# Query product ahead of a gather, and a context split ahead of a reduction, in steps 1 and 2 of a windowed cross-attention kernel

## The chip, the cores and the metric

The kernel runs on one core of a Trainium2 chip. The metric is device time in microseconds, lower is better. Engines of the core: TensorE (PE, with PEld for its weight loads), VectorE (DVE), ScalarE (ACT), GpSimd (POOL) and SyncE (SP, which here only issues DMAs). They run their own instruction lists and meet at semaphores.

## The reference

Tokens x (8 batches of 512 tokens, 256 features) attend to a context of the same shape, each token only to the three context rows around its index. The indices lie in 0 to 63.

```python
q = split(rmsnorm(x_tokens, gamma_q) @ Wq.T)          # 16 heads of 16 features
kn = rmsnorm(ctx, gamma_kv)
k = split(kn @ Wk.T)
v = split(kn @ Wv.T)
mask = (jnp.abs(ctx_pos - ctx_index_per_token[:, :, None]) <= 1)[:, None]
scores = jnp.einsum('bhqd,bhkd->bhqk', q, k) / math.sqrt(hd)
w = jnp.square(jax.nn.relu(scores))
w = jnp.where(mask, w, 0.0)
denom = jnp.maximum(w.sum(-1, keepdims=True), EPS_DEN)
out = jnp.einsum('bhqk,bhkd->bhqd', w / denom, v)
return x_tokens + out @ Wo.T
```

## The kernel before

**Tiling.** The 4096 tokens are 32 tiles of 128, taken in 16 pairs; a pair g has tiles s = 0 and 1, and is called a step. Since all indices lie below 64, a batch u needs only 66 context rows: `kv_project(u)` multiplies them with Wk and Wv into `kv_ps`, ACT and DVE split the result into a high and a low part, and SP's DMAs place it in `table`. Four tiles (two steps) use one batch's table.

**A step g.** `query(g)` is 12 matmuls into `q_ps` (L1341), `query_copy(g)` brings it to `q_sb` (ACT L678). `keys(g, s)` and `values(g, s)` gather the three context rows of each token by a one-hot matmul, three each (L1391), into `k_ps` and `v_ps`. `product(g, s)` (DVE L1041) multiplies gathered keys with the query, `reduce(g)` (DVE L1049) sums to scores, `rectify(g)` (ACT L684, L688) makes squared weights, `weights(g)` (DVE L1014, L1020, L1025, L1031) normalizes them to `w_sb`. `values_copy(g, s)` (ACT L695) brings `v_ps` to `v_sb`, `weigh(g)` (POOL L509) multiplies values and weights, `transpose_sum(g)` (PE L1418), `attention_high` and `attention_low` (ACT L711, DVE L1061), and `project_out(g)` (PE L1341 into `o_ps`) end it. Each of `k_ps` and `v_ps` holds one tile: `keys` waits until the tile before has been multiplied, `values` until it has been copied.

**Splits.** High and low parts are made in pairs too: `columns_high` (ACT L664) and `columns_low` (POOL L499) for the token columns, `context_high(u)` (ACT L626) and `context_low(u, u)` (DVE L960, a subtraction of two tensors in SBUF) for a batch's context. `context_low(u, u)` is what `kv_project(u)` waits for. `square_tokens` (ACT L704), `ctx_variance` (DVE L946), `ctx_sqrt` (ACT L606), `norms[0]` (DVE L996) and `context_root_square` (ACT L631) are parts of the norms.

**Order.** Each engine's order is written out by hand in the code: steps 0 to 2 line by line, steps 3 to 15 in a loop. There is no scheduler. The waits on which the change bears are these:

```python
def query(g):
    pe.wait_ge(cols_split, g + 1)
    if g >= 1:
        pe.wait_ge(pair_q, g)
    if g >= 2:
        pe.wait_ge(pair_w, g - 1)
def values_copy(g, s):
    act.wait_ge(tile_v, 2 * g + s + 1)
def weigh(g):
    pool.wait_ge(tile_v_copied, 2 * g + 2)
    pool.wait_ge(pair_w, g + 1)
```

Of the kernel before, what the change touches and what calls it, by code (L numbers as in the profile page):

```python
# [17 lines left out]
B, S, D, H = 8, 512, 256, 16  # L18
# [16 lines left out]
AHEAD = 2  # L35
# [6 lines left out]
def is_first(n):  # L42
    return isinstance(n, int) and n == 0
# [33 lines left out]
def window_attention(nc, x_rows, x_cols, ctx_rows, ctx_cols, idx_cols, idx_all, gammas, wq, wkv, wo, out):  # L77
    with ExitStack() as stack:
# [517 lines left out]
        def _(act):  # L596
# [7 lines left out]
            def ctx_sqrt(g, slots):  # L604
                act.wait_ge(ctx_var, g + 1)
                nc.scalar.activation(c_root[:, slots], c_var[:, slots], ACT.Sqrt).then_inc(ctx_root, 1)  # L606
# [13 lines left out]
            def near():  # L620
# [8 lines left out]
                def context_root_square(g, slots):  # L629
                    act.wait_ge(rms_step, 4 * g + 1)  # L630
                    nc.scalar.activation(norm_ps[g][:, 0, 0:slots.stop - slots.start], c_r0[:, slots],  # L631
                                         ACT.Square).then_inc(rms_step, 1)
# [41 lines left out]
                def query_copy(g):  # L674
                    act.wait_ge(q_done, g + 1)
                    if g >= 2:
                        act.wait_ge(tile_prod, 2 * (g - 1))
                    nc.scalar.activation(q_sb[:, g % 2, :], q_ps[:, :], ACT.Copy).then_inc(pair_q, 1)  # L678

                def rectify(g):  # L680
                    act.wait_ge(scored, g + 1)
                    if g + 1 < NP:
                        act.wait_ge(pair_q, g + 2)
                    nc.scalar.activation(rect_ps, score[:, g % 2, :], ACT.Relu).then_inc(rectified, 1)  # L684
                    act.wait_ge(rectified, g + 1)
                    if g >= 1:
                        act.wait_ge(pair_w, g)
                    nc.scalar.activation(w_raw[:, :], rect_ps, ACT.Square).then_inc(squared, 1)  # L688

                def values_copy(g, s):  # L690
                    n = WIN * D
                    act.wait_ge(tile_v, 2 * g + s + 1)
                    if g >= 2:
                        act.wait_ge(pair_wv, g - 1)
                    nc.scalar.activation(v_sb[:, g % 2, s * n:(s + 1) * n], v_win[:, 0:n], ACT.Copy).then_inc(tile_v_copied, 1)  # L695

                def square_tokens(g, s):
                    t = 2 * g + s
                    act.wait_ge(x_loaded, 16 * (g // 2 + 1))
                    if t > 0:  # L700
                        act.wait_ge(x_squared, t)
                    if g >= 2:
                        act.wait_ge(bounded, g - 1)
                    nc.scalar.activation(x_sq[:, :], x_sb[:, t, :], ACT.Square, scale=SQ_SCALE,  # L704
                                         accum_out=x_ss[:, g % 2, s:s + 1]).then_inc(x_squared, 1)
# [60 lines left out]
                make_onehot(1)  # L766
                values_copy(0, 1)
                square_tokens(1, 0)
                values_copy(1, 0)
                ctx_sqrt(1, slice(AHEAD, B))  # L770
                square_tokens(1, 1)
                query_copy(2)
                rectify(1)
                values_copy(1, 1)
                context_root_square(1, slice(AHEAD, B))

                columns_high(4)
                values_copy(2, 0)
# [39 lines left out]
            def other():  # L818
# [83 lines left out]
                for t in range(NT - LAG, NT):  # L902
                    attention_high(t, t, a_bank(t))

            either(act, near, other)

        @block.vector
        def _(dve):
# [34 lines left out]
            def ctx_variance(g, slots, sums):  # L943
                if not is_first(g):
                    dve.wait_ge(ctx_rms, g)
                nc.vector.tensor_scalar(c_var[:, slots], sums, 1.0 / D, EPS_RMS, ALU.mult, ALU.add).then_inc(ctx_var, 1)  # L946
# [11 lines left out]
            def context_low(u, slot):  # L958
                dve.wait_ge(cT_high, u)
                nc.vector.tensor_tensor(cT_hl[:, 1, :, :].rearrange("p k r -> p (k r)"), cT[:, slot, :],  # L960
                                        cT_hl[:, 0, :, :].rearrange("p k r -> p (k r)").bitcast(F32),
                                        ALU.subtract).then_inc(cT_split, 1)
# [6 lines left out]
            def near():  # L969
# [77 lines left out]
                def reduce(g):  # L1047
                    dve.wait_ge(tile_prod, 2 * g + 2)
                    nc.vector.tensor_reduce(score[:, g % 2, :],  # L1049
                                            prod[:, :, :].rearrange("p s n -> p (s n)").rearrange("p (a d) -> p a d", d=HD),  # L1050
                                            AX.X, ALU.add).then_inc(scored, 1)
# [90 lines left out]
                product(1, 1)  # L1142
                dve.wait_ge(squares_summed, 2)
                ctx_variance(1, slice(AHEAD, B), o_ps[0:ROWS, AHEAD:B])
                reduce(1)
                norms[0]()
                context_low(2, 2)

                product(2, 0)
                weights(1)  # L1150
# [38 lines left out]
            def other():  # L1189
# [129 lines left out]
                residual(NT - 1)  # L1319

            either(dve, near, other)

        @block.tensor
        def _(pe):
# [12 lines left out]
            def project(to, columns, weights_hl, which=range(len(PARTS))):  # L1337
                for n in which:
                    x, y = PARTS[n]
                    for k in range(KC):  # L1340
                        last = nc.tensor.matmul(to, columns[:, x, k, :], weights_hl[:, y, k, :],  # L1341
                                                start=(n == 0 and k == 0), stop=(n == len(PARTS) - 1 and k == KC - 1))
                return last

            def near():
# [26 lines left out]
                def kv_project(u):  # L1372
                    pe.wait_ge(cT_split, u)
                    if u >= 2:
                        pe.wait_ge(lo_ready, u)
                        pe.wait_ge(onehot_made, u if u <= 3 else u - 1)
                    project(kv_ps[0:ROWS, :], cT_hl, wkv_hl).then_inc(kv_ready, 1)
# [7 lines that stand above are left out]
                    for s in range(2):  # L1385
                        last = project(q_ps[:, s * D:(s + 1) * D], xT_hl[:, g % 2, :, s], wq_hl)
                    last.then_inc(q_done, 1)

                def gather(b, i, to, at, done):
                    for j in range(WIN):  # L1390
                        last = nc.tensor.matmul(to[:, j * D:(j + 1) * D], onehot_near[:, b % 2, i * P:(i + 1) * P],  # L1391
                                                table[:, b, j, at:at + D], start=True, stop=True)
                    last.then_inc(done, 1)

                def keys(g, s):
                    t = 2 * g + s
                    b, i = t // TPB, t % TPB
                    if i == 0:
                        pe.wait_ge(onehot_made, b + 1)
                        if b == 0:  # L1400
                            pe.wait_ge(first_k_low, WIN)
                        else:
                            pe.wait_ge(table_loaded, 32 * WIN * b)
                    if t > 0:
                        pe.wait_ge(tile_prod, t)
                    gather(b, i, k_win, 0, tile_k)

                def values(g, s):
                    t = 2 * g + s
                    if t > 0:  # L1410
                        pe.wait_ge(tile_v_copied, t)
                    gather(t // TPB, t % TPB, v_win, D, tile_v)
# [63 lines left out]
                spread(1)  # L1476
                values(0, 1)
                keys(1, 1)
                values(1, 0)
                query(2)  # L1480
                values(1, 1)

                pe.wait_ge(ident_ready, 1)
                keys(2, 0)
                kv_project(2)
                keys(2, 1)
                values(2, 0)
                transpose_sum(0)
# [34 lines left out]
            def other():  # L1523
# [63 lines left out]
                for t in range(NT - LAG, NT):  # L1587
                    if t + 1 < NT:
                        transpose_sum(t + 1, t + 1, a_bank(t + 1))
                    project_out(t, t, o_bank(t))  # L1590

            either(pe, near, other)

# [37 lines left out]
```

## Time and profile before

| what | us |
|---|---|
| median of three runs | 130.24 |
| the three runs | 128.73, 130.24, 130.94 |
| the profiled execution's own time | 128.75 |
| its span, first to last instruction | 127.0 |
| PE busy | 118.1 (93%) |
| DVE busy | 103.7 (82%) |
| ACT busy | 97.4 (77%) |
| POOL busy | 87.0 (68%) |

The difference of 1.75 us between the profiled execution's time and its span lies outside the first and last instruction.
### The profile page before, as it was taken

How to read it: one execution, taken by the hardware profiler on the slowest of the kernel's cores; microseconds unless marked ns; L12 is line 12 of the kernel's file. 1: busy time of each engine (PE TensorE's matmuls, PEld its weight loads, DVE VectorE, ACT ScalarE, POOL GpSimd, SP SyncE). 2: the span in 40 equal slices, each digit the busy share in tenths (PEclk: the TensorE clock that was granted, in tenths of full speed). 3: DMA queues.
4: the chain of work that ended last, by engine and by line, in shares of the span. 5: the costliest groups of instructions: out<-in, count | busy, mean ns of one | idle time of the engine just before them, and what ended most of it. 6: DMA issues, size and time to landing. Idle time of an engine off the chain costs nothing.

```text
span 127.0 us, 2815 instructions
## 1 busy us (share of the span) xinstructions
PE 118.1 (93%) x926; PEld 111.1 (87%) x926; DVE 103.7 (82%) x192; ACT 97.4 (77%) x240; POOL 87.0 (68%) x62
## 2 busy tenths in 40 slices
PE   6977999799999999999999999999999999997970
PEld 6867988669998989998999899989999999996860
DVE  3797689996996979987997889796979788899650
ACT  4467769878997979897989799878988989673400
POOL 5007590949196694989598959895989894949800
PEclk9999999999999999999999999999999999999996
DMA  3896334873761897727771678267790202020243
GB/s 68 224 369 189 87 86 106 223 251 114 264 161 48 199 254 251 195 97 255 210 217 68 200 244 208 96 178 252 199 356 21 83 0 83 5 83 0 83 165 101
DMA packets 11237, 19.98 MB, mean 157 GB/s; under 512 B 1728, under 2 KB 3008, under 8 KB 11216
## 3 DMA queue, kind: packets, MB, share of 16 engines
q1 hardware_dynamic: 10896, 19.31, 50.1%
q10 hardware_dynamic: 320, 0.43, 1.2%
q8 instruction: 9, 0.15, 0.5%
q14 instruction: 12, 0.10, 0.2%
HBM read 10.03 MB, written 4.19 MB: 112 GB/s over the span
## 4 chain that ended last, share of the span: by engine, by line
PE 70%; DVE 10%; issue 8%; SPq 5%; DMA 3%; ACT 1%; DVEq 0%
PE o_ps L1341 16%; PE q_ps L1341 15%; PE a_ps L1418 13%; PE v_ps L1391 8%; PE k_ps L1391 7%; PE kv_ps L1341 7%; DMA xT<-x_cols 3%; DVE score L1049 3%; PE k_ps L1418 1%; SPq L376 1%; PE kv_ps L1370 1%; DVE prod L1041 1%; DVE q_ps L1025 1%; DVE wv L1076 1%; DVE score L1056 1%
## 5 line engine op out<-in xcount | busy, mean ns | idle before, releaser
L509 POOL TENSOR_TENSOR wv<-v_sb,w_sb 128x1536 f32<-128x1536 f32 x14 | 39.5, 2820 | 2.5 <-DVE w_sb L1031 1.9
L499 POOL TENSOR_TENSOR xT_hl<-xT,xT_hl 128x512 fp32r<-128x512 f32 x16 | 20.8, 1297 | 27.9 <-ACT xT_hl L664 27.9
L1041 DVE TENSOR_TENSOR prod<-k_ps,q_sb 128x768 f32<-128x768 f32 x32 | 30.6, 956 | 6.7 <-PE k_ps L1391 4.7
L1341 PE MATMUL q_ps<-wq_hl,xT_hl 128*128 128x256 f32 x192 | 26.1, 284 | 0.6 <-POOL xT_hl L499 0.6
L695 ACT ACTIVATE v_sb<-v_ps 128x768 f32<-128x768 f32 x31 | 25.2, 814 | 1.3 <-PE v_ps L1391 1.1
L1049 DVE TENSOR_REDUCE score<-prod 128x96 f32<-128x1536 f32 x15 | 26.2, 1744 | 0.0
L1341 PEld LDWEIGHTS q_ps<-wq_hl,xT_hl 128*128 128x128 f32 x192 | 24.5, 188 | 1.4 <-issue 0.9
L1341 PE MATMUL o_ps<-wo_hl,aT_hl 128*128 128x256 f32 x180 | 24.3, 283 | 0.0
L1341 PEld LDWEIGHTS o_ps<-wo_hl,aT_hl 128*128 128x128 f32 x180 | 22.9, 188 | 0.7
L1418 PE MATMUL a_ps<-ident,wv 128*128 128x128 f32 x168 | 20.6, 272 | 0.0
L1418 PEld LDWEIGHTS a_ps<-ident,wv 128*128 128x128 f32 x168 | 18.7, 140 | 0.0
L1391 PE MATMUL v_ps<-table,onehot 128*128 128x256 f32 x96 | 17.4, 289 | 0.9 <-ACT v_sb L695 0.8
L539 POOL TENSOR_TENSOR x_sb<-o_sb,x_sb 128x512 f32<-128x512 f32 x14 | 18.0, 1287 | 0.0
L1391 PE MATMUL k_ps<-table,onehot 128*128 128x256 f32 x96 | 17.7, 293 | 0.0
L1391 PEld LDWEIGHTS v_ps<-table,onehot 128*128 128x128 f32 x96 | 13.5, 188 | 1.5 <-ACT v_sb L695 1.4
L1391 PEld LDWEIGHTS k_ps<-table,onehot 128*128 128x128 f32 x96 | 13.6, 189 | 0.3
L704 ACT ACTIVATE x_sq<-x_sb 128x256 f32<-128x256 f32 x32 | 13.3, 415 | 0.1
L678 ACT ACTIVATE q_sb<-q_ps 128x512 f32<-128x512 f32 x16 | 9.6, 597 | 4.9 <-PE q_ps L1341 4.8
L1341 PE MATMUL kv_ps<-wkv_hl,cT_hl 128*66 128x512 f32 x42 | 10.9, 395 | 0.3 <-DVE cT_hl L960 0.3
L664 ACT ACTIVATE xT_hl<-xT 128x512 fp32r<-128x512 f32 x16 | 10.0, 626 | 1.1 <-DMA xT<-x_cols 1.1
L1061 DVE TENSOR_TENSOR aT_hl<-a_ps,aT_hl 128x512 fp32r<-128x512 f32 x14 | 9.5, 681 | 0.8 <-ACT aT_hl L711 0.8
L724 ACT ACTIVATE o_sb<-o_ps 128x512 f32<-128x512 f32 x14 | 8.4, 597 | 1.7 <-PE o_ps L1341 1.2
(123 smaller groups left out, 150.5 us busy)
## 6 DMA issues: line engine op xcount, KB each, us to landing
xT<-x_cols SPq DMA_DIRECT2D x16, 256.0 KB, 3.1
x_sb<-x_rows SPq DMA_DIRECT2D x8, 512.0 KB, 4.4
out<-x_sb SPq DMA_DIRECT2D x15, 256.0 KB, 3.1
table<-kv_hi SPq DMA_DIRECT2D x21, 128.0 KB, 2.5
table<-kv_lo SPq DMA_DIRECT2D x21, 128.0 KB, 2.4
cT<-ctx_cols SPq DMA_DIRECT2D x1, 396.0 KB, 7.1
o_sb<-wkv ACTq DMA_DIRECT2D x1, 256.0 KB, 3.0
o_sb<-wkv SPq DMA_DIRECT2D x1, 256.0 KB, 4.6
```

What stands on the lines that cost most here:

```text
L499: nc.gpsimd.tensor_tensor(xT_hl[:, g % 2, 1].rearrange("p s k t -> p (s k t)"), xT[:, g % 2].rearrange("p s k t -> p (s k t)"), xT_hl[:, g ...
L509: nc.gpsimd.tensor_tensor(wv[:, g % 2, :].rearrange("p (a d) -> p a d", d=HD), v_sb[:, g % 2, :].rearrange("p (a d) -> p a d", d=HD), w_sb ...
L539: nc.gpsimd.tensor_tensor(rows, o_sb[:, g % 2, :], rows, ALU.add).then_inc(pair_res, 1)
L664: nc.scalar.activation(xT_hl[:, g % 2, 0].rearrange("p s k t -> p (s k t)"), xT[:, g % 2].rearrange("p s k t -> p (s k t)"), ACT.Copy).the ...
L678: nc.scalar.activation(q_sb[:, g % 2, :], q_ps[:, :], ACT.Copy).then_inc(pair_q, 1)
L695: nc.scalar.activation(v_sb[:, g % 2, s * n:(s + 1) * n], v_win[:, 0:n], ACT.Copy).then_inc(tile_v_copied, 1)
L704: nc.scalar.activation(x_sq[:, :], x_sb[:, t, :], ACT.Square, scale=SQ_SCALE, accum_out=x_ss[:, g % 2, s:s + 1]).then_inc(x_squared, 1)
L1041: nc.vector.tensor_tensor(prod[:, s, :].rearrange("p (j d) -> p j d", j=WIN), k_win[:, 0:WIN * D].rearrange("p (j d) -> p j d", j=WIN), q_ ...
L1049: nc.vector.tensor_reduce(score[:, g % 2, :], prod[:, :, :].rearrange("p s n -> p (s n)").rearrange("p (a d) -> p a d", d=HD), AX.X, ALU.a ...
L1341: last = nc.tensor.matmul(to, columns[:, x, k, :], weights_hl[:, y, k, :], start=(n == 0 and k == 0), stop=(n == len(PARTS) - 1 and k == K ...
L1391: last = nc.tensor.matmul(to[:, j * D:(j + 1) * D], onehot_near[:, b % 2, i * P:(i + 1) * P], table[:, b, j, at:at + D], start=True, stop= ...
L1418: last = nc.tensor.matmul(to[:, k * P:(k + 1) * P], wv[:, slot, at + j * D + k * P:at + j * D + (k + 1) * P], ident[:, :], start=(j == 0), ...
```

## The change

The code of steps 1 and 2 is written in another order on three engines. No instruction is added or removed, and none changes its shape. POOL and SP keep their lists.

```diff
@@ ACT @@
                 square_tokens(1, 0)
+                ctx_sqrt(1, slice(AHEAD, B))
+                query_copy(2)
                 values_copy(1, 0)
-                ctx_sqrt(1, slice(AHEAD, B))
                 square_tokens(1, 1)
-                query_copy(2)
                 rectify(1)
+                context_root_square(1, slice(AHEAD, B))
                 values_copy(1, 1)
-                context_root_square(1, slice(AHEAD, B))
@@ DVE @@
                 ctx_variance(1, slice(AHEAD, B), o_ps[0:ROWS, AHEAD:B])
+                context_low(2, 2)
                 reduce(1)
                 norms[0]()
-                context_low(2, 2)
@@ PE @@
                 keys(1, 1)
+                query(2)
                 values(1, 0)
-                query(2)
-                values(1, 1)

                 pe.wait_ge(ident_ready, 1)
                 keys(2, 0)
                 kv_project(2)
+                values(1, 1)
                 keys(2, 1)
```

PE in step 1, before. The rows are `keys(1, 1)`, `values(1, 0)`, `query(2)`, `values(1, 1)`, `keys(2, 0)`, `kv_project(2)`, `keys(2, 1)`, `values(2, 0)`:

```order
L1391 MATMUL k_ps<-table,onehot 128x256 x3
L1391 MATMUL v_ps<-table,onehot 128x256 x3
L1341 MATMUL q_ps<-wq_hl,xT_hl 128x256 x12
L1391 MATMUL v_ps<-table,onehot 128x256 x3
L1391 MATMUL k_ps<-table,onehot 128x256 x3
L1341 MATMUL kv_ps<-wkv_hl,cT_hl 66x512 x6
L1391 MATMUL k_ps<-table,onehot 128x256 x3
L1391 MATMUL v_ps<-table,onehot 128x256 x3
```

The same stretch of PE now:

```order
L1391 MATMUL k_ps<-table,onehot 128x256 x3
L1341 MATMUL q_ps<-wq_hl,xT_hl 128x256 x12
L1391 MATMUL v_ps<-table,onehot 128x256 x3
L1391 MATMUL k_ps<-table,onehot 128x256 x3
L1341 MATMUL kv_ps<-wkv_hl,cT_hl 66x512 x6
L1391 MATMUL v_ps<-table,onehot 128x256 x3
L1391 MATMUL k_ps<-table,onehot 128x256 x3
L1391 MATMUL v_ps<-table,onehot 128x256 x3
```

`query(2)` has passed one gather, `values(1, 0)`, and the gather `values(1, 1)` has moved behind `keys(2, 0)` and `kv_project(2)`.

DVE in step 1, as a difference. L960 is `context_low(2, 2)`, L1049 `reduce(1)`, and the last row `product(2, 0)`:

```order
 L1041 TENSOR_TENSOR prod<-k_ps,q_sb 128x768
 L946 TENSOR_SCALAR c_var<-o_ps 66x6
+L960 TENSOR_TENSOR cT_hl<-cT,cT_hl 128x132
 L1049 TENSOR_REDUCE score<-prod 128x96
 L996 RECIPROCAL c_r<-c_root 66x6
-L960 TENSOR_TENSOR cT_hl<-cT,cT_hl 128x132
 L1041 TENSOR_TENSOR prod<-k_ps,q_sb 128x768
```

`context_low(2, 2)` has passed `reduce(1)` and the small reciprocal, and now stands between the variance and `reduce(1)`.

ACT in step 1 now. L678 is `query_copy(2)`, the two L695 are `values_copy(1, 0)` and `values_copy(1, 1)`, L684 and L688 are `rectify(1)`, L664 is `columns_high(4)`:

```order
L606 ACTIVATE c_root<-c_var 66x6
L678 ACTIVATE q_sb<-q_ps 128x512
L695 ACTIVATE v_sb<-v_ps 128x768
L704 ACTIVATE x_sq,x_ss<-x_sb 128x256
L684 ACTIVATE q_ps<-score 128x96
L688 ACTIVATE w_raw<-q_ps 128x96
L631 ACTIVATE o_ps<-c_r 66x6
L695 ACTIVATE v_sb<-v_ps 128x768
L664 ACTIVATE xT_hl<-xT 128x512
```

Before, `values_copy(1, 0)` stood first of these, `query_copy(2)` stood right ahead of `rectify(1)`, and L631 behind `values_copy(1, 1)`.

## Rows read from the trace of the kernel before

**Rows 1.** The page's row of TensorE's granted clock, 40 slices.

```profile
PEclk9999999999999999999999999999999999999996
```

**Rows 2.** Busy time by stretch; columns PE, PEld, DVE, ACT, POOL, PEclk, DMA, GB/s.

```profile
36.00:100.00 64.00, 64.00 (x508) 61.05 (x507) 54.94 (x87) 55.80 (x138) 52.34 (x30) 1.00 0.61 182
```

**Rows 3.** Timeline of PE, steps 1 to 3; start, duration, instruction, idle before.

```profile
22.22 0.51 PE L1391 MATMUL k_ps<-table,onehot 128*128 128x256 f32 x3
23.55 0.62 PE L1391 MATMUL v_ps<-table,onehot 128*128 128x256 f32 x3 [0.82 <-ACT v_sb L695]
24.02 1.60 PE L1341 MATMUL q_ps<-wq_hl,xT_hl 128*128 128x256 f32 x12
...
25.81 0.52 PE L1391 MATMUL k_ps<-table,onehot 128*128 128x256 f32 x3
26.60 1.59 PE L1341 MATMUL kv_ps<-wkv_hl,cT_hl 128*66 128x512 f32 x6 [0.28 <-DVE cT_hl L960]
28.03 0.52 PE L1391 MATMUL k_ps<-table,onehot 128*128 128x256 f32 x3
28.39 0.52 PE L1391 MATMUL v_ps<-table,onehot 128*128 128x256 f32 x3
...
33.99 1.47 PE L1418 MATMUL a_ps<-ident,wv 128*128 128x128 f32 x12
```

**Rows 4.** Timeline of DVE, step 1 and the start of step 2.

```profile
22.61 0.25 DVE L1031 TENSOR_TENSOR w_sb<-w_raw,q_ps 128x96 f32<-128x96 f32 x1
22.84 0.96 DVE L1041 TENSOR_TENSOR prod<-k_ps,q_sb 128x768 f32<-128x768 f32 x1
23.72 0.15 DVE L946 TENSOR_SCALAR c_var<-o_ps 66x6 f32<-66x6 f32 x1
23.84 1.75 DVE L1049 TENSOR_REDUCE score<-prod 128x96 f32<-128x1536 f32 x1
25.51 0.18 DVE L996 RECIPROCAL c_r<-c_root 66x6 f32<-66x6 f32 x1
25.61 0.94 DVE L960 TENSOR_TENSOR cT_hl<-cT,cT_hl 128x132 fp32r<-128x132 f32 x1
26.47 0.95 DVE L1041 TENSOR_TENSOR prod<-k_ps,q_sb 128x768 f32<-128x768 f32 x1
...
28.25 0.26 DVE L1031 TENSOR_TENSOR w_sb<-w_raw,q_ps 128x96 f32<-128x96 f32 x1
```

**Rows 5.** Timeline of POOL, steps 1 and 2.

```profile
22.30 1.27 POOL L499 TENSOR_TENSOR xT_hl<-xT,xT_hl 128x512 fp32r<-128x512 f32 x1 [3.11 <-ACT xT_hl L664]
23.58 2.82 POOL L509 TENSOR_TENSOR wv<-v_sb,w_sb 128x1536 f32<-128x1536 f32 x1
...
29.51 2.81 POOL L509 TENSOR_TENSOR wv<-v_sb,w_sb 128x1536 f32<-128x1536 f32 x1
34.99 1.29 POOL L499 TENSOR_TENSOR xT_hl<-xT,xT_hl 128x512 fp32r<-128x512 f32 x1 [2.66 <-ACT xT_hl L664]
```

**Rows 6.** Timeline of DVE, two other instructions of line 960.

```profile
15.56 0.51 DVE L960 TENSOR_TENSOR cT_hl<-cT,cT_hl 128x132 fp32r<-128x132 f32 x1
...
33.81 0.28 DVE L960 TENSOR_TENSOR cT_hl<-cT,cT_hl 128x132 fp32r<-128x132 f32 x1
```

**Rows 7.** Timeline of POOL beside the first of them.

```profile
14.63 1.29 POOL L499 TENSOR_TENSOR xT_hl<-xT,xT_hl 128x512 fp32r<-128x512 f32 x1 [1.36 <-ACT xT_hl L664]
```

**Rows 8.** Timeline of ACT, step 1.

```profile
22.68 0.82 ACT L695 ACTIVATE v_sb<-v_ps 128x768 f32<-128x768 f32 x1
...
26.34 0.25 ACT L684 ACTIVATE q_ps<-score 128x96 f32<-128x96 f32 x1
...
26.77 0.81 ACT L695 ACTIVATE v_sb<-v_ps 128x768 f32<-128x768 f32 x1
```

**Rows 9.** The table DMAs of batch 1, low part: issues, and time to landing.

```profile
L384 SPq DMA_DIRECT2D table<-kv_lo x3: 594/596/601, 21.3 to 22.6; - x3
...
DMA to landing us min/median/max: 2.4/2.4/2.9
```

## The prediction

> **What bounds the kernel now.** I read the stretch table first, then the timelines of the engines side by side. From 36 to 100 us PE is busy 64.00 of 64.00 us while DVE, ACT and POOL have 9 or more to spare [rows 2]: the loop runs at PE's pace, and its clock is granted in full all the way but for the last slice [rows 1]. A change in steps 1 and 2 can therefore do one thing to the end: move the moment from which PE runs unbroken. What PE loses there is never made up, since nothing later waits for anything but PE.
>
> In the stretch that is rewritten PE waits twice [rows 3]. After `keys(1, 1)` at 22.22 (three gathers take 0.36 by PE's pace, 28.03 to 28.39) it is free at 22.58, and `values(1, 0)` starts at 23.55: 0.97 lost, put down to ACT's copy of the tile before, 22.68 + 0.82 = 23.50 [rows 8]. After `keys(2, 0)`, 25.81 + 0.36 = 26.17, it stands until 26.60 for `context_low(2, 2)` on DVE: 0.43 lost. 1.40 us in all. From 26.60 it runs without a gap.
>
> **DVE's split is the odd row.** L960 takes 0.28 us at 33.81 [rows 6], but 0.94 at 25.61 [rows 4] and 0.51 at 15.56 [rows 6]. All three have the same shape. At 33.81 POOL stands idle (its weighing ended at 29.51 + 2.81 = 32.32, the next instruction starts at 34.99) [rows 5]. The 0.94 one ends at 26.55, and POOL's weighing, 23.58 + 2.82, ends at 26.40 [rows 5]. The 0.51 one ends at 16.07, and POOL's subtraction beside it, 14.63 + 1.29, ends at 15.92 [rows 7]. Both end 0.15 us after the POOL instruction that was running when they started. DVE's reduction at 23.84 runs beside the same weighing and takes 1.75 [rows 4], so it is not DVE as such that is held, but this subtraction, which reads two SBUF tensors. I read that as: L960 is held until POOL's running instruction is over, then needs 0.15 us.
>
> The Trainium skill, page "SBUF — State Buffer", section "SBUF: two separate sides", says why: a VectorE instruction with two SBUF inputs and a GpSimd one that reads SBUF need the same port pair, and whoever starts first has it for its whole instruction. By this rule the split now meets the whole weighing, and the sum is the one below, +1.3 us. If one took the two long rows for chance, the split would cost 0.28 in its new place and the sum would be the first rival's, 0. The trace agrees with the rule in the two ends named above.
>
> **The change, part by part.**
>
> *The split ahead of the reduction (DVE).* Nothing ahead of it on any engine changes: `product(1, 1)` at 22.84 and the variance at 23.72 stay [rows 4]. So `context_low(2, 2)` starts at about 23.84, where the reduction started. POOL began `weigh(0)` at 23.58, 0.26 us earlier [rows 5]; it waits for `columns_low(3)` on POOL itself and for ACT's copy that ends at 23.50, both unmoved. The split is then held until 26.40 and ends at 26.55: exactly when it ended before. `kv_project(2)` gains nothing. But `reduce(1)`, now behind it, starts at 26.47 (before, DVE's next instruction started 0.86 after the split's 25.61, so 0.08 before its end) instead of 23.84: 2.63 us later. The bounds of this term: 0.28 of DVE time if it isn't held, 2.71 if it is. I take the latter, by the two rows that are nearest.
>
> From there: `reduce(1)` 26.47, the reciprocal 1.67 later at 28.14, `product(2, 0)` 0.10 after that at 28.24, ending 0.96 later at 29.20 (the steps are the starts of [rows 4]). Before, it started at 26.47. `keys(2, 1)` waits for it and starts 0.05 later, as `kv_project(2)` did after its split: 29.25. The first gathers after a wait take 0.47 (23.55 to 24.02), so `values(2, 0)` can start at 29.72. Before: 28.39 [rows 3]. That is **+1.33 us**.
>
> *The query ahead of the values (PE).* `query(2)` could start at 22.58, but it waits for `weights(0)`, whose last row ends at 22.61 + 0.25 = 22.86 [rows 4]; say 22.91. It takes 1.43 (24.02 to 25.81 less one gather group), to 24.34. `values(1, 0)` follows without a wait, since the copy was done at 23.50, and `keys(2, 0)` could start at 24.70. It also needs batch 1's table: the last low part was issued at 22.6 and takes 2.4, of three at most 2.9 or so to land, 25.0 to 25.5 [rows 9]. So PE saves 0.64 of its first wait, and all of it goes into the second: it is at `kv_project(2)` by 25.1 to 26.0 and stands until 26.60. The move is worth 0 here.
>
> *The values behind the projection (PE).* `values(1, 1)` runs from about 28.03 to 28.39 and lies in the time in which PE would wait for `product(2, 0)` anyway, so its own 0.36 costs nothing. Its copy is the second path to `values(2, 0)`: ACT stands at `rectify(1)` until `reduce(1)` ends at 28.22, starts it at 28.25, reaches the copy 0.43 later plus 0.10 for the root's square that is now ahead of it, 28.78, and ends it at 29.59, 0.81 later [rows 8]; PE could go on at 29.65. The key path (29.72) is later by 0.07, so this costs nothing beside it. If the key path were gone, this one would give +1.26.
>
> *The ACT order.* `query_copy(2)` waits for PE's query at about 24.5; behind it stand `values_copy(1, 0)`, the token squares and `rectify(1)`. All are done long before `reduce(1)` ends, so 0. `ctx_sqrt` needs only the variance at 23.87.
>
> *What is late next.* `columns_high(4)` and so `columns_low(4)` come behind the late copy: at about 30.2 on POOL instead of 28.26, so `weigh(1)` runs at about 31.4 to 34.2 instead of 29.51 to 32.32. `transpose_sum(1)` needs it at 33.99 + 1.33 = 35.3 [rows 3]: 1.1 us of slack. DVE's step 2, `attention_low(0)` first, waits for PE's transposes through ACT and so moves with PE, by 1.33, not by DVE's own delay. The pattern of step 3 is then the old one, 1.33 later, and SP's DMAs, which hang on the same events, keep their distance. The sum is **+1.33 us**, to 127.0 + 1.33 = 128.3 of span and 128.75 + 1.33 = 130.1 for an execution like the profiled one. That one is the lower end of the runs shown; on their median, 130.24, it gives **131.5**, 1.0% slower. About 2% is what a measurement of this kernel can tell from no change, and three runs lie 2.2 us apart, so this will hardly be seen in the times, but plainly in the profile.
>
> **Rivals.**
>
> *The split isn't held.* For it: only two rows show the hold, and the margin by which POOL is first is 0.26 us, small enough that an execution could turn it round. Against it: both rows fit to 0.01 us, and nothing ahead of either engine is moved. Then the reduction starts at 24.04, `product(2, 0)` needs only `keys(2, 0)`, and PE goes through: `keys(2, 0)` at 25.0 to 25.5 when the table lands, `kv_project(2)` 0.47 later, `values(1, 1)` 1.43 later at 26.9 to 27.4, its result some 0.52 later at 27.4 to 27.9, copied by ACT in 0.81, and `values(2, 0)` at 28.25 to 28.8 against 28.39. The late gather gives back what the query saved: -0.15 to +0.4, **130.1 to 130.6** on the median. Thus even the best case holds no gain worth the name.
>
> *The delay reaches the next split.* The slower side by over 2%. `context_low(3, 3)` will start at 33.81 + 1.33 = 35.14, and `weigh(1)` ends at about 34.2. From 0.9 us of further delay on POOL (a late column load ahead of `columns_low(4)` would do it) this split is held too, and `product(3, 0)` and PE with it, by what goes beyond. A delay by one whole weighing, 2.8 us, would cost 1.9 more: 131.5 + 1.9 = **133.4**. For it: the gap in which POOL stands idle there narrows from 32.32 to 34.99, 2.7 us, to about 34.2 to 36.3, 2.1. Against it: nothing in the rows delays POOL by that much.
>
> *The change doesn't take place.* The order written is the order of the lists, so this is no case of its own.
>
> **Chances.** The held split 0.75; not held 0.15; the next split held too 0.05; 0.05 for what I don't see, such as PE's clock falling in the two new waits of 1.1 to 1.5 and 0.9 us (it stayed at full through the old waits [rows 1]). The range goes from below the first rival, 129.7, to 132.6, which takes in the forecast with half the spread of the runs on top and leaves out the next split. Slower by over 2%, above 132.85: 0.05 for the second rival and as much again for the spread of the runs. Faster by over 2%, below 127.6, has no case, 0.02.
>
> **What the profile after would show.** Right: L960 starts near 23.84 and is drawn over some 2.7 us, ending 0.15 after POOL's L509; `reduce(1)` starts near 26.5, `product(2, 0)` near 28.2; PE starts `kv_project(2)` at 26.6 still, waits there over 1 us and again some 0.9 us before `keys(2, 1)`, put down to DVE's L1041; from `values(2, 0)` on all is 1.3 later. Wrong: L960 at 0.28; or `weigh(0)` starting behind the split; or PE waits in the loop that take up the delay, against [rows 2].

## The result

| what | before | changed |
|---|---|---|
| median of 42 runs each, us | 130.16 | 130.81 |
| lowest and highest, us | 128.40, 130.99 | 129.64, 132.21 |
| the profiled execution's own time, us | 128.75 | 130.93 |
| its span, us | 127.0 | 129.2 |

The ratio is 1.0115, with a 95% interval of 1.009 to 1.014: slower by 1.5 us, within 2%. Ratios here and below leave out every run more than 1.5% above the fastest of its kernel, which are 18 of the 42 before and 6 of the 42 changed, while medians are of all runs, so the two need not agree. Over all 42 runs the changed kernel is slower by 1.0 us in the mean and 0.65 in the median, and its lowest and highest run are both 1.2 higher. That it is slower is clear of the noise; how much slower depends on the measure, from 0.65 to 1.5 us. The forecast was 131.5 us in a range of 129.7 to 132.6, and +1.33 us, a ratio of 1.010.

**DVE after**, the timeline that answers to [rows 4] (start, duration, instruction):

```profile
24.53 0.15 DVE L946 TENSOR_SCALAR c_var<-o_ps 66x6 f32<-66x6 f32 x1
24.60 2.71 DVE L960 TENSOR_TENSOR cT_hl<-cT,cT_hl 128x132 fp32r<-128x132 f32 x1
27.23 1.74 DVE L1049 TENSOR_REDUCE score<-prod 128x96 f32<-128x1536 f32 x1
28.90 0.17 DVE L996 RECIPROCAL c_r<-c_root 66x6 f32<-66x6 f32 x1
29.11 0.96 DVE L1041 TENSOR_TENSOR prod<-k_ps,q_sb 128x768 f32<-128x768 f32 x1
```

**POOL after**, the weighing and what follows it, against [rows 5]:

```profile
24.35 2.81 POOL L509 TENSOR_TENSOR wv<-v_sb,w_sb 128x1536 f32<-128x1536 f32 x1
30.93 1.29 POOL L499 TENSOR_TENSOR xT_hl<-xT,xT_hl 128x512 fp32r<-128x512 f32 x1 [3.77 <-ACT xT_hl L664]
32.18 2.81 POOL L509 TENSOR_TENSOR wv<-v_sb,w_sb 128x1536 f32<-128x1536 f32 x1
```

The split starts 0.25 us behind the weighing, which ends at 24.35 + 2.81 = 27.16. The split ends at 27.31, 0.15 later. It has the shape that takes 0.28 with POOL idle, and it takes 2.71, the number forecast.

**PE after**, against [rows 3]; the idle time before an instruction and its releaser in brackets:

```profile
23.03 0.51 PE L1391 MATMUL k_ps<-table,onehot 128*128 128x256 f32 x3
23.88 1.67 PE L1341 MATMUL q_ps<-wq_hl,xT_hl 128*128 128x256 f32 x12 [0.33 <-DVE w_sb L1031]
25.39 0.51 PE L1391 MATMUL v_ps<-table,onehot 128*128 128x256 f32 x3
25.74 0.52 PE L1391 MATMUL k_ps<-table,onehot 128*128 128x256 f32 x3
27.37 1.60 PE L1341 MATMUL kv_ps<-wkv_hl,cT_hl 128*66 128x512 f32 x6 [1.11 <-DVE cT_hl L960]
28.80 0.51 PE L1391 MATMUL v_ps<-table,onehot 128*128 128x256 f32 x3
30.12 0.62 PE L1391 MATMUL k_ps<-table,onehot 128*128 128x256 f32 x3 [0.81 <-DVE prod L1041]
30.58 0.51 PE L1391 MATMUL v_ps<-table,onehot 128*128 128x256 f32 x3
...
35.49 0.51 PE L1391 MATMUL k_ps<-table,onehot 128*128 128x256 f32 x3
```

The three waits are the three that were named: the query for the weights, the projection for the split, `keys(2, 1)` for the product. From `keys(1, 1)` at 23.03 to `values(2, 0)` at 30.58 are 7.55 us, against 6.17 before (22.22 to 28.39): +1.38. To have all reordered work within the measure, I use below the **stretch**, from the start of `keys(1, 1)` to the start of `keys(3, 0)`: 35.49 - 23.03 = **12.46**, against 33.28 - 22.22 = **11.06** before, +1.40. Behind it PE is as unbroken as in [rows 2]:

```profile
36.00:100.00 64.00, 64.00 (x507) 61.02 (x507) 55.41 (x91) 56.24 (x137) 51.53 (x29) 1.00 0.66 188
```

The span is longer by 2.2 us, not 1.4. The remaining 0.81 lies ahead of the change: `keys(1, 1)` itself is at 23.03 instead of 22.22. The stretch table of the changed kernel, with the granted clock in the third column from the end, shows what differs there:

```profile
8.00:9.00 1.00, 1.00 (x8) 1.00 (x8) 1.00 (x3) 0.47 (x2) 0.00 (x0) 0.65 1.02 412
9.00:10.00 1.00, 1.00 (x7) 1.00 (x7) 0.93 (x6) 1.00 (x4) 0.00 (x0) 0.50 1.06 355
10.00:11.00 1.00, 1.00 (x6) 1.00 (x6) 0.45 (x2) 0.35 (x2) 0.86 (x1) 0.50 1.14 340
11.00:12.00 1.00, 1.00 (x9) 1.00 (x7) 0.00 (x0) 0.00 (x0) 0.58 (x1) 0.65 0.46 155
```

For some 3 us TensorE was granted half its clock, 1.2 GHz, behind a wait of 0.85 us for ACT at 6.7 to 7.6. The kernel before has that wait too, 0.81 us, and kept full clock behind it in its trace. This code isn't touched by the change, so one profiled pair can't be compared by its spans. A stretch can be compared where the clock stays full within it in both traces, as it does here.

### The profile page after: what moved, and what is told of

Same layout as the page of the kernel before. It is cut to its first block, busy times and chain, and to the rows that moved or that the text cites. A ratio compares the mean times of both kernels' runs of the same rounds, so it can differ in the third digit from the quotient of the medians.

```text
span 129.2 us, 2815 instructions
## 1 busy us (share of the span) xinstructions
PE 119.4 (92%) x926; PEld 112.5 (87%) x926; DVE 105.3 (82%) x192; ACT 97.7 (76%) x240; POOL 87.0 (67%) x62
## 4 chain that ended last, share of the span: by engine, by line
PE 72%; DVE 14%; issue 4%; DMA 3%; ACT 3%; SPq 0%; DVEq 0%; ACTq 0%
PE o_ps L1341 16%; PE q_ps L1341 15%; PE a_ps L1418 13%; PE k_ps L1391 8%; PE v_ps L1391 8%; PE kv_ps L1341 5%; DMA cT<-ctx_cols 3%; DVE score L1049 3%; DVE prod L1041 2%; DVE cT_hl L960 2%; PE k_ps L1418 1%; PE kv_ps L1370 1%; DVE table L986 1%; DVE table L980 1%; PE kv_ps L1358 1%
## 5 line engine op out<-in xcount | busy, mean ns | idle before, releaser
L1049 DVE TENSOR_REDUCE score<-prod 128x96 f32<-128x1536 f32 x15 | 26.1, 1743 | 0.0
L695 ACT ACTIVATE v_sb<-v_ps 128x768 f32<-128x768 f32 x31 | 25.2, 814 | 0.5 <-PE v_ps L1391 0.3
L678 ACT ACTIVATE q_sb<-q_ps 128x512 f32<-128x512 f32 x16 | 9.6, 599 | 5.1 <-PE q_ps L1341 5.1
L664 ACT ACTIVATE xT_hl<-xT 128x512 fp32r<-128x512 f32 x16 | 10.0, 626 | 0.0
## 6 DMA issues: line engine op xcount, KB each, us to landing
table<-kv_hi SPq DMA_DIRECT2D x21, 128.0 KB, 2.4
table<-kv_lo SPq DMA_DIRECT2D x21, 128.0 KB, 2.4
```

The lines of the kernel that those rows point to most:

```text
L664: nc.scalar.activation(xT_hl[:, g % 2, 0].rearrange("p s k t -> p (s k t)"), xT[:, g % 2].rearrange("p s k t -> p (s k t)"), ACT.Copy).the ...
L1049: nc.vector.tensor_reduce(score[:, g % 2, :], prod[:, :, :].rearrange("p s n -> p (s n)").rearrange("p (a d) -> p a d", d=HD), AX.X, ALU.a ...
```

## Experiments

Stretch and `keys(1, 1)` are read from the one trace of each kernel. Medians are of all its runs, followed by the median of the kernel before, measured beside it.

| kernel | `keys(1, 1)` at | L960, us | stretch | median, runs | before | ratio, 95% |
|---|---|---|---|---|---|---|
| before | 22.22 | 0.94 | 11.06 | | | |
| changed | 23.03 | 2.71 | 12.46 | 130.81, 42 | 130.16 | 1.0115, 1.009 to 1.014 |
| e1_split_back | 21.85 | 0.90 | 12.20 | 130.19, 4 | 129.83 | 1.0128, 1.005 to 1.021 |
| e2_split_only | 21.89 | 2.71 | 12.46 | 130.64, 4 | 129.83 | 1.0158, 1.009 to 1.023 |
| e3_split_one_earlier | 21.89 | 0.85 | 10.78 | 130.01, 10 | 129.83 | 1.0039, 0.996 to 1.011 |
| e4_query_only | 22.77 | 0.90 | 11.37 | 130.34, 4 | 129.83 | 1.0124, 1.001 to 1.024 |
| d1_split_early | 21.86 | 0.28 | 10.54 | 129.61, 4 | 130.25 | 0.9931, 0.982 to 1.005 |
| d1_again (same kernel as d1) | 22.93 | 0.28 | 12.00 | 129.70, 12 | 129.84 | 1.0041, 0.999 to 1.009 |
| d2_projection_in_the_gap | 23.29 | 0.28 | 10.46 | 129.18, 6 | 130.25 | 0.9975, 0.992 to 1.003 |
| w1_warm | 23.51 | 0.90 | 11.01 | 128.42, 6 | 130.25 | 0.9941, 0.987 to 1.001 |
| w2_gap_and_warm | 23.53 | 0.28 | 10.46 | 130.23, 6 | 130.25 | 0.9981, 0.989 to 1.008 |
| w3_fill | 21.85 | 0.90 | 11.01 | 128.46, 12 | 129.84 | 0.9992, 0.995 to 1.004 |
| d3_early_and_fill | 21.85 | 0.28 | 10.54 | 129.10, 12 | 129.84 | 1.0018, 0.998 to 1.006 |
| a1_changed_and_fill | 21.88 | 2.71 | 12.45 | 129.98, 12 | 129.39 | 1.0107, 1.006 to 1.015 |

**The split alone, and all but the split.** The first puts the split back in the changed kernel, the second moves only the split in the kernel before.

```diff
@@ e1_split_back, against the changed kernel, DVE @@
-                context_low(2, 2)
                 reduce(1)
                 norms[0]()
+                context_low(2, 2)
@@ e2_split_only, against the kernel before, DVE @@
+                context_low(2, 2)
                 reduce(1)
                 norms[0]()
-                context_low(2, 2)
```

> The changed kernel with only the split, context_low(2, 2), put back behind reduce(1) and the reciprocal on DVE. Measure: the stretch on PE from the start of keys(1, 1) to the start of keys(3, 0), 11.06 us in the kernel before and 12.46 in the changed one. Theory (the hold of the split behind POOL's weighing is the whole cost, by way of reduce(1)): with the split back, L960 takes 0.9 again and reduce(1) starts behind the variance; the key path is as before, but the late gather of the values leaves its own path: kv_project(2) from 26.6 to 28.03, values(1, 1), its result 0.52 later, ACT's copy 0.81, so values(2, 0) at about 29.45 on the clock of the kernel before instead of 28.39: stretch 12.1. Rival (the late gather costs nothing, only the hold does): 11.06. Second rival (PE's order is the sole cause): 12.46, no change.

> The kernel before with only the split, context_low(2, 2), moved ahead of reduce(1) on DVE; PE and ACT keep their old order. Theory of the hold: L960 starts 0.26 us behind POOL's weighing and takes 2.7 us, reduce(1) starts 2.6 later than before, and keys(2, 1) waits for product(2, 0): stretch from keys(1, 1) to keys(3, 0) 11.06 + 1.35 = 12.4, as in the changed kernel, so nearly all of the loss without any of PE's moves. Rival (PE's moves are the cause): L960 at 0.3 or its delay hidden, stretch 11.1 or less.

PE with the split put back, with 1.16 and 0.55 us of waiting, and ACT's copy of the late gather, which the second wait is for:

```profile
26.18 1.60 PE L1341 MATMUL kv_ps<-wkv_hl,cT_hl 128*66 128x512 f32 x6 [1.16 <-DVE cT_hl L960]
27.62 0.52 PE L1391 MATMUL v_ps<-table,onehot 128*128 128x256 f32 x3
27.97 0.51 PE L1391 MATMUL k_ps<-table,onehot 128*128 128x256 f32 x3
29.04 0.62 PE L1391 MATMUL v_ps<-table,onehot 128*128 128x256 f32 x3 [0.55 <-ACT v_sb L695]
...
28.17 0.81 ACT L695 ACTIVATE v_sb<-v_ps 128x768 f32<-128x768 f32 x1 [1.65 <-PE v_ps L1391]
```

DVE, POOL and PE with the split moved alone:

```profile
23.46 2.71 DVE L960 TENSOR_TENSOR cT_hl<-cT,cT_hl 128x132 fp32r<-128x132 f32 x1
...
23.21 2.82 POOL L509 TENSOR_TENSOR wv<-v_sb,w_sb 128x1536 f32<-128x1536 f32 x1
...
26.23 1.58 PE L1341 MATMUL kv_ps<-wkv_hl,cT_hl 128*66 128x512 f32 x6 [0.28 <-DVE cT_hl L960]
28.98 0.62 PE L1391 MATMUL k_ps<-table,onehot 128*128 128x256 f32 x3 [1.17 <-DVE prod L1041]
```

The split alone gives 12.46, the whole of the loss. Everything but the split gives 12.20, four fifths of it (1.14 of 1.40), by another wait, that of `values(2, 0)` for ACT's copy of the late gather. The loss therefore has two causes, and they don't add: the first suffices alone and the second nearly, they delay the same instructions side by side, and the later one counts. That the second is the late gather, and not the query's move or ACT's order, is read from this wait; the late gather was not moved alone. Whoever undid only the move that looks guilty would have got back 0.26 us.

**The hold tested at another place.** In the changed kernel, the split one place further ahead, in front of `product(1, 1)`, where POOL is in the middle of a different instruction:

```diff
                 weights(0)
+                context_low(2, 2)
                 product(1, 1)
                 dve.wait_ge(squares_summed, 2)
                 ctx_variance(1, slice(AHEAD, B), o_ps[0:ROWS, AHEAD:B])
-                context_low(2, 2)
                 reduce(1)
```

> The changed kernel with the split one place further ahead on DVE, in front of product(1, 1). There POOL runs columns_low(3), which started 0.5 us earlier and has 0.76 left, so the theory of the hold says that L960 ends 0.15 after that instruction and takes 0.9 us, not 2.7 and not 0.28; POOL's weighing starts after it. product(1, 1) is 0.8 later, reduce(1) about where it was in the kernel before. PE: kv_project(2) no longer waits for the split, and the late gather sets the end: stretch from keys(1, 1) to keys(3, 0) 11.0 to 11.5. Rival (the split is slow in any place of this stretch, because of DMAs or ACT beside it): 2.7 us wherever it stands. Second rival (no hold by that kind of instruction): 0.28.

DVE of this kernel:

```profile
22.40 0.85 DVE L960 TENSOR_TENSOR cT_hl<-cT,cT_hl 128x132 fp32r<-128x132 f32 x1
```

POOL of this kernel:

```profile
21.82 1.28 POOL L499 TENSOR_TENSOR xT_hl<-xT,xT_hl 128x512 fp32r<-128x512 f32 x1 [2.67 <-ACT xT_hl L664]
```

POOL ends at 23.10, the split at 23.25: 0.15 again, and 0.85 us, where 0.9 was forecast. So the hold follows what POOL is doing, not the place in the program or the traffic beside it. In four traces of the hold the distance between the two ends is 0.15 (changed), 0.14 (split alone: 26.17 and 26.03), 0.16 (split put back: 26.13 and 25.97) and 0.15. With the hold short, all the rest of the change gives 10.78, 0.28 us less than before. The times don't show it (1.0039, with an interval that reaches from 0.996 to 1.011).

**The query alone.**

```diff
@@ PE @@
+                query(2)
                 values(1, 0)
-                query(2)
                 values(1, 1)
@@ ACT @@
+                ctx_sqrt(1, slice(AHEAD, B))
+                query_copy(2)
                 values_copy(1, 0)
-                ctx_sqrt(1, slice(AHEAD, B))
                 square_tokens(1, 1)
-                query_copy(2)
```

> The kernel before with only query(2) ahead of values(1, 0) on PE, values(1, 1) right behind, and ACT's query_copy(2) and ctx_sqrt ahead of values_copy(1, 0). DVE's order is the old one. The prediction's term: the move is worth 0, since what it saves at the first wait is lost at kv_project(2), which starts when the split ends: stretch from keys(1, 1) to keys(3, 0) 11.06 within 0.1. Rival (it is worth what the first wait shrinks by, 0.6): 10.4. Rival on the other side (query_copy(2) ahead of the copy of the values delays values(1, 1) and all behind it): 11.5.

PE and ACT of this kernel; the ACT rows are `query_copy(2)` and `values_copy(1, 0)`:

```profile
25.14 0.52 PE L1391 MATMUL v_ps<-table,onehot 128*128 128x256 f32 x3
26.69 0.62 PE L1391 MATMUL v_ps<-table,onehot 128*128 128x256 f32 x3 [1.03 <-ACT v_sb L695]
...
25.34 0.60 ACT L678 ACTIVATE q_sb<-q_ps 128x512 f32<-128x512 f32 x1 [0.67 <-PE q_ps L1341]
25.83 0.81 ACT L695 ACTIVATE v_sb<-v_ps 128x768 f32<-128x768 f32 x1
```

The stretch is 11.37, 0.31 more than before, so the value of 0 is missed and the rival on the other side (11.5) is nearer. `query_copy(2)` ahead of the copy of the values makes that copy late, and `values(1, 1)`, right behind, waits 1.03 us for it. In the changed kernel that gather stands behind the projection and doesn't meet this wait.

**Toward a version that beats both.** The split far ahead, where POOL is idle, and then the projection moved into PE's first wait:

```diff
@@ d1_split_early, DVE @@
                 kv_low(1, 1)
+                context_low(2, 2)
...
                 norms[0]()
-                context_low(2, 2)
@@ d2_projection_in_the_gap, besides, PE @@
                 keys(1, 1)
+                kv_project(2)
...
                 keys(2, 0)
-                kv_project(2)
+                transpose_sum(0)
                 keys(2, 1)
                 values(2, 0)
-                transpose_sum(0)
-                values(2, 1)
                 query(3)
+                values(2, 1)
```

On ACT the second also has `attention_high(0)` ahead of `values_copy(2, 0)`.

> The kernel before with only the split, context_low(2, 2), moved far ahead on DVE, behind kv_low(1, 1), where POOL stands idle in every trace so far. Theory of the hold: L960 takes 0.28 there, kv_project(2) no longer waits for it and starts right behind keys(2, 0), so PE saves the 0.43 us that it lost there: stretch from keys(1, 1) to keys(3, 0) 11.06 - 0.43 = 10.6. Rival (the split's 0.2 us ahead of weights(0) and product(1, 1) delays the chain by way of DVE): 11.0.

> As the kernel with the early split, and kv_project(2) right behind keys(1, 1) on PE, in the wait for ACT's copy of the values; transpose_sum(0) between keys(2, 0) and keys(2, 1), and query(3) ahead of values(2, 1), to fill the waits for product(2, 0) and for ACT's copy; ACT makes attention_high(0) ahead of values_copy(2, 0). Theory (what PE loses in this stretch is the whole of the change's effect, so filling the waits gives their 1.4 us back but for 0.3 to 0.6): stretch from keys(1, 1) to keys(3, 0) 10.1 to 10.4, and 0.7 to 0.9 us less in the times, ratio 0.993 to 0.995. Rival (project_out(0) waits for attention_low(0), which is no earlier): 10.8.

DVE with the early split, at 20.48, with POOL idle from 19.18 to 21.80:

```profile
20.48 0.28 DVE L960 TENSOR_TENSOR cT_hl<-cT,cT_hl 128x132 fp32r<-128x132 f32 x1
```

0.28 us and a stretch of 10.54: the 0.52 us are there in the trace. The second kernel gains only 0.08 more, since `product(2, 0)` then stands 1.08 us for its keys and `query(3)` waits for the weights; it missed its 10.1 to 10.4. Its trace, too, has the clock at half from about 8 to 11.5 us, behind a wait of 0.83. The first of the two was then run again, twelve times.

> The kernel with the early split once more, with more timed runs. Its trace showed a stretch from keys(1, 1) to keys(3, 0) of 10.54 us against 11.06, so its times should be 0.5 us below those of the kernel before: ratio 0.996. If the hold's theory holds only in the trace and not in the times: 1.000.

No gain shows: 1.0041, 0.999 to 1.009, and over all runs a median of 129.70 against 129.84. Its new trace has a stretch of 12.00 with the same code. Clock and PE there, the stretch table first:

```profile
25.00:26.00 1.00, 1.00 (x7) 1.00 (x6) 1.00 (x1) 0.73 (x2) 1.00 (x1) 0.50 1.02 299
26.00:27.00 1.00, 1.00 (x7) 1.00 (x7) 0.57 (x2) 0.57 (x4) 1.00 (x1) 0.50 1.00 354
```

and the timeline of PE:

```profile
24.22 1.01 PE L1391 MATMUL v_ps<-table,onehot 128*128 128x256 f32 x3 [0.78 <-ACT v_sb L695]
25.03 2.71 PE L1341 MATMUL q_ps<-wq_hl,xT_hl 128*128 128x256 f32 x12
```

The query's twelve matmuls take 2.71 us at half clock, 1.60 at full [rows 3]. The granted clock fell at about 24.1, in the wait behind `keys(1, 1)`. That cost 12.00 - 10.54 = 1.46 us, nearly three times what the early split gives.

**The clock.** To keep it up at the start, matmuls of ones (their result is not used) were added in PE's wait of 0.8 us ahead of the first products. The first edit is that of `w1_warm` and `w2_gap_and_warm`, the second that of the other three:

```diff
                 sum_squares(0, AHEAD, 0, k_win, 1)
-                keep_warm(3, v_win)
+                keep_warm(9, v_win)
@@ w3_fill, d3_early_and_fill, a1_changed_and_fill @@
-                keep_warm(3, v_win)
+                keep_warm(6, v_win)
```

> The kernel before with nine matmuls of ones instead of three ahead of the first products, which fill PE's wait of 0.8 us at 6.8 to 7.6. The trace of the changed kernel shows the granted clock at half from 8.3 to 11.7 us and everything behind it 0.8 later, which the kernel before doesn't show in its trace. Theory (the runs above 130 are those in which the clock falls behind this wait): the times gather near 128.5, the median falls by 1 us or more, the ratio is 0.99. Rival (the fall doesn't hang on this wait, or the spread has another cause, such as the first loads): the same median and the same spread. Other side: the added matmuls are late and hold up the first products, 0.2 us slower.

> The kernel with the projection in the gap and the nine matmuls of ones together. If both theories hold the gains add, since one lies ahead of step 1 and the other in it: ratio 0.983 to 0.987. If the clock theory fails: as the kernel with the projection in the gap alone, 0.993 to 0.995.

> The kernel before with six matmuls of ones instead of three ahead of the first products. Nine were too many: each takes 0.2 us, not the 0.1 that I had reckoned, and the first products began at 9.6 instead of 7.6. Three more take 0.6 of the 0.8 us of the wait, so the first products begin at 7.6 as before and PE has no wait over 0.3 us ahead of them. Theory (the fall of the granted clock behind this wait makes part of the spread): no half clock between 8 and 12 us in the trace, the times' median 0.5 to 1.5 us lower. Rival (the spread comes from elsewhere): times as before, 128.4 to 131.

> The early split and the six matmuls of ones together. If both hold: 0.5 us less than w3_fill, ratio 0.985 to 0.992. If only the split counts: 0.996, as the early split alone.

With nine, the trace shows the first products 2.0 us late and a span of 128.3, but five of the six runs took 128.36 to 128.77. The trace is of the sixth run, of 130.01 us, in which TensorE worked at little more than half pace at the start. PE in that trace, and with six:

```profile
6.18 3.68 PE L1330 MATMUL v_ps<-ones 128*128 128x128 f32 x18
...
5.82 1.58 PE L1330 MATMUL v_ps<-ones 128*128 128x128 f32 x12
8.02 0.75 PE L1358 MATMUL a_ps<-wkv_hl,table 128*128 128x256 f32 x4 [0.62 <-ACT wkv_hl L611]
```

Half as many records again took over twice as long. The "too many" in the expectation for six was thus read from a slow start. At full pace nine would have ended at about 5.82 + 1.58 + 0.67 = 8.1 us, an estimate with the 0.67 that three more take, which may be why the other five runs lost nothing. With the projection in the gap and nine together, the times spread from 128.2 to 131.7, so the two gains don't add.

With six, all twelve runs lie between 128.28 and 129.59 us, while of the 29 runs of the kernel before beside them 14 were above 130. The medians are 128.46 and 129.84. The ratio is 0.9992 (0.995 to 1.004), because it leaves 13 of those 14 out: what goes is the upper half of the spread, and the best runs are no faster. But the wait was hardly filled: it is 0.62 us in the trace, where at most 0.3 was expected, since ACT released the first products later, at 8.02 instead of 7.6. How the added matmuls work is therefore not shown. Adding the early split to them gave two runs at 127.9 and 128.0, and ten from 128.9 to 129.7, a median of 129.10: missed, as the split's 0.5 us were expected on top.

That the clock makes a good part of the spread can be read from the runs of the kernel before. Of those 29, nine had a mean granted clock of 0.992 or more and eight of them took 128.2 to 129.0 us; ten had 0.985 to 0.987 and took 129.3 to 130.2; ten had 0.98 or less and took 130.3 to 130.7. The ninth of the first group, at 1.0, took 130.19: the recorded clock isn't all of it.

**The changed kernel with the six matmuls.**

> The changed kernel with six matmuls of ones instead of three ahead of the first products, to be held against the kernel before with the same six (median 128.46, most runs between 128.28 and 128.49). If the matmuls of ones keep the clock up at the start in this kernel too, the change's own cost stands alone: the trace shows keys(1, 1) at 21.9 and a stretch to keys(3, 0) of 12.4 to 12.5, and the median is 128.46 + 1.4 = 129.9, against 130.8 of the changed kernel without them. Rival (the changed kernel's new waits of 1.1 and 0.8 us in step 1 bring the clock down there instead, as one trace of the early split showed it in that place): half clock near 27 to 31 us and a median of 130.8 or more.

The median is 129.98, forecast 129.9, and the ratio to the kernel before without the added matmuls 1.0107. The upper runs did not go here: seven are between 129.78 and 130.03, five between 130.93 and 131.46. PE of this kernel:

```profile
21.88 0.51 PE L1391 MATMUL k_ps<-table,onehot 128*128 128x256 f32 x3
...
26.22 1.59 PE L1341 MATMUL kv_ps<-wkv_hl,cT_hl 128*66 128x512 f32 x6 [1.19 <-DVE cT_hl L960]
27.65 0.51 PE L1391 MATMUL v_ps<-table,onehot 128*128 128x256 f32 x3
28.97 0.62 PE L1391 MATMUL k_ps<-table,onehot 128*128 128x256 f32 x3 [0.81 <-DVE prod L1041]
...
34.33 0.52 PE L1391 MATMUL k_ps<-table,onehot 128*128 128x256 f32 x3
```

Stretch 12.45, `keys(1, 1)` at 21.88, span 128.1. Against the kernel before with the same six matmuls (span 126.5, stretch 11.01, 128.46) the change costs 1.44 in the stretch, 1.50 in the lowest run and 1.52 in the median. The two were not measured side by side: the kernel before without the added matmuls had a median of 129.84 beside the one and 129.39 beside the other, so the last digit of the 1.52 means little. It is the nearest to a price of the change by itself.

## Why the prediction was right

- **The bound.** Right. PE stays unbroken behind step 2, and from `keys(3, 0)` to the end of the span both traces take 93.7 us (127.0 - 33.28 and 129.2 - 35.49), so nothing of the delay is made up. The slack of the other engines was misread in one case: ACT has 64.00 - 55.80 = 8.2 us to spare in [rows 2], not 9 or more, which changes nothing.
- **The split is held by POOL's weighing.** Right, 2.71 us, and shown by moving it to a place with another POOL instruction and to one with none. That it is the two SBUF inputs that matter, as the Trainium skill, "SBUF — State Buffer", section "SBUF: two separate sides", says, was not varied in an experiment. The traces agree with it in two instructions that are not held: `reduce(1)`, with one input, takes 1.75 beside the weighing [rows 4] and 1.74 with POOL idle in the changed kernel, and `product`, with the keys in PSUM (`k_ps`) and only the query in SBUF, takes 0.96 at 22.84 beside `columns_low(3)` and 0.95 at 26.47 with POOL idle [rows 4, rows 5].
- **The sum, +1.33.** The trace gives +1.38 to `values(2, 0)` and +1.40 for the stretch, the runs +1.5 by the ratio (1.0115 of 130.2), +1.0 in the mean and +0.65 in the median. That the ratio came so near to 1.010 is partly luck, since it hangs on which runs are counted, and the forecast of 131.5 is 0.7 above the median of 130.81; what confirms the sum is the trace. The step in the chain that was a little short: `product(2, 0)` started 0.21 behind the reciprocal, not 0.10.
- **The late gather as a path of its own, +1.26.** The wait is there in the trace with the split put back, and the size was 1.14. It was a clause in the prediction, and the experiments make it half of the lesson.
- **The query's move, worth 0.** True only in the company of the late gather. Alone it costs 0.31. The step that failed is the ACT order, which I put at 0: `query_copy(2)` delays the copy behind it.
- **The first rival** held -0.15 to +0.4 without the hold; with a hold of only 0.85 the stretch was 0.28 shorter. The table's landing, which I let hold up `keys(2, 0)` until 25.0 at the earliest, held up nothing: in the changed kernel they followed the gather before them without a wait, at 25.74 - 0.81 = 24.93 by the times of [rows 3].
- **What the spread is.** I took it for noise that is there in any case. Part of it goes with TensorE's clock, and it may have hidden the trace's gains in the times. The prediction had a fall of the clock in the new waits among the things with 0.05 together; in the changed kernel's trace it stayed up through them and fell behind the old wait at 7 us. The wait for the split is given there as 1.1 to 1.5 us, while its own times, PE arriving at 25.1 to 26.0 and going on at 26.60, make it 0.6 to 1.5; the trace has 1.11.

## What to carry to other kernels

A small VectorE instruction with two inputs in SBUF, like the split here, can cost what is left of the GpSimd instruction beside it: look at what GpSimd does at the new place, and at who is queued behind, before moving one ahead. When several moves are made at once, undo each alone and make each alone; two delays side by side hide one another, and the sum of the parts (1.14 + 1.40) isn't the whole (1.40). And measure a stretch inside the trace as well as the time, since other causes, here the clock, can move the time by as much.

## What the runs showed of the hardware

- The DVE subtraction ended 0.14 to 0.16 us after the POOL instruction that was running when it started, in the four kernels named above, its own time in them going from 0.85 to 2.71 us. In the kernels with the early split, with POOL idle, it took 0.28.
- The granted clock fell to half behind PE waits of 0.85 us (changed kernel, near 8 us) and 0.83 (projection in the gap, near 8 us) and in one of 0.78 us (the early split's second trace, near 24 us), and stayed at full behind waits of the same length in other executions of the same instructions. At half clock twelve matmuls took 2.71 us instead of 1.60. In the changed kernel full clock stood through waits of 1.11 and 0.81 us in step 1.
- In the early split's second trace the first products took 1.23, 1.05 and 0.96 us per four matmuls, against 0.74, 0.64 and 0.64 before, while the granted clock reads 1.00 there. The traces of `e4_query_only`, `w1_warm` and `w2_gap_and_warm` are slow at the start too, also at a recorded 1.00: in these four the eight small matmuls near 5.2 us (L1350) take 1.06 or 1.07 us, in the others 0.64 to 0.74, and their `keys(1, 1)` is late. The record of the clock doesn't show every slow stretch; durations do.
- Each matmul of ones appears as two records. Three more of them took 1.58 - 0.91 = 0.67 us at full pace (with six against the kernel before), 0.22 each; the first three took 0.91 us in the kernel before and 1.63 in the early split's second trace.
- Open: why the early split's 0.5 us, plain in two traces, doesn't arrive in the times, with or without the added matmuls, and why five of the twelve runs of the changed kernel with six added matmuls took over 130.9 us, four of them with a mean granted clock of 1.0. A clock that falls more often in step 1 would do it, and one trace shows it so, but how often wasn't counted.
